# A graph network on one core: half of the sum one-hots of layer 0 made by ScalarE as a relu of one minus a distance

## What was changed

For each quad of the main items, VectorE makes the one-hots of items 0 and 1, and ScalarE those of items 2 and 3: two activations write the absolute distance of a column's number to the edge's place, and one writes relu(1 - distance) for both, into a ring of three pairs. ScalarE makes the pair of quad q + 1 at the start of quad q, ahead of its weighing. Closing one-hots made ahead are now 41 of 49, since the new buffers take the room of six. VectorE's ring holds four one-hots in place of five. In layer 1 a semaphore is shared, and nothing else there changes.

```diff
-READY = W - 2
+READY = W + 3 - 11
...
-        SUM_ROWS, SUM_HOTS, SORT_HOTS = 4, 5, 8
+        SUM_ROWS, SORT_HOTS = 4, 8
+        BY_SCALAR, PAIR_HOTS = 2, 3
+        BY_VECTOR = 4 - BY_SCALAR
+        SUM_HOTS = 2 * BY_VECTOR
...
+        def hot_number(i):
+            q, k = divmod(i, 4)
+            return q * BY_VECTOR + k if i < T else T // 4 * BY_VECTOR + i - T - READY
...
+            def hots_of(q):
+                got.done(e, block_of(4 * q))
+                if q:
+                    e.wait_ge(s_away, 2 * q)
+                for k in range(BY_SCALAR):
+                    i = 4 * q + BY_VECTOR + k
+                    ins = e.activation(away[:, k, :], iota_q[:, 1:P + 1], ACT.Abs, bias=loc_all[:, i:i + 1], scale=-1.0)
+                ins.then_inc(s_away, 1)
+                e.wait_ge(s_away, 2 * q + 1)
+                if q >= PAIR_HOTS:
+                    summed.done(e, 4 * (q - PAIR_HOTS) + 3)
+                e.activation(late_hot[:, q % PAIR_HOTS, :, :], away, ACT.Relu, bias=one_p[:], scale=-1.0)\
+                    .then_inc(s_away, 1)
...
+            hots_of(0)
             for i in range(ITEMS):
+                if i % 4 == 0 and i + 4 < T:
+                    hots_of(i // 4 + 1)
                 for t in slots_at(i):
                     slot(t)
...
                 if j is None:
-                    hot.done(e, i)
+                    if k < BY_VECTOR:
+                        hot.done(e, hot_number(i))
+                        one_hot = sum_hot[:, hot_number(i) % SUM_HOTS, :]
+                    else:
+                        e.wait_ge(s_away, 2 * q + 2)
+                        one_hot = late_hot[:, q % PAIR_HOTS, k - BY_VECTOR, :]
                     added.free(e, i, SUM_BANKS)
...
-                if j is None or j >= READY:
+                if j is not None and j >= READY or j is None and i % 4 < BY_VECTOR:
                     if j is None:
                         got.done(e, block_of(i))
-                    summed.free(e, i, SUM_HOTS)
-                    e.tensor_scalar(sum_hot[:, i % SUM_HOTS, :], iota_s[:, 1:P + 1], loc_all[:, i:i + 1], None,
+                        summed.free(e, i, 8)
+                    else:
+                        summed.done(e, i - SUM_HOTS)
+                    e.tensor_scalar(sum_hot[:, hot_number(i) % SUM_HOTS, :], iota_s[:, 1:P + 1], loc_all[:, i:i + 1], None,
                                     ALU.is_equal).then_inc(hot.sem, 1)
```

More of the change, by code:

```diff
@@ L233, in build @@
         x_t = cut(2 * D).rearrange("p (s k n) -> p s k n", s=2, k=KC)
-        SUM_ROWS, SUM_HOTS, SORT_HOTS = 4, 5, 8
+        SUM_ROWS, SORT_HOTS = 4, 8
+        BY_SCALAR, PAIR_HOTS = 2, 3
+        BY_VECTOR = 4 - BY_SCALAR
+        SUM_HOTS = 2 * BY_VECTOR
+        OPEN_HOTS = SUM_HOTS + PAIR_HOTS * BY_SCALAR + (BY_SCALAR + 1) // 2
+        assert T % 4 == 0 and BT % 4 == 0 and (W - 1) % 4 == 0
         FOUR, FOURS = 4, 3
@@ L256, in build @@
         sum_hot = cut(SUM_HOTS * P).rearrange("p (s n) -> p s n", s=SUM_HOTS)
+        late_hot = cut(PAIR_HOTS * BY_SCALAR * P).rearrange("p (s k n) -> p s k n", s=PAIR_HOTS, k=BY_SCALAR)
+        away = cut(BY_SCALAR * P, BF16).rearrange("p (k n) -> p k n", k=BY_SCALAR)
+        assert cut.at <= OPEN_HOTS * P
         hot_q = cut(FOURS * P * FOUR, F16).rearrange("p (s q k) -> p s q k", s=FOURS, k=FOUR)
@@ L268, in build @@
         apart, vacant = cut(CC), cut(CC)
-        assert cut.at <= SUM_HOTS * P + READY * P
-        close_hot = walk_s[:, SUM_HOTS * P:(SUM_HOTS + READY) * P].rearrange("p (s n) -> p s n", s=READY)
+        assert cut.at <= OPEN_HOTS * P + READY * P
+        close_hot = walk_s[:, OPEN_HOTS * P:(OPEN_HOTS + READY) * P].rearrange("p (s n) -> p s n", s=READY)
         cut = Cut(node_a)
@@ L805, in build @@
         hot, summed, added = (Count(sem(n)) for n in ("s_hot", "s_summed", "s_added"))
+        s_away = sem("s_away")
         SUM_BANKS, SUM_AT, RANK_AT = 3, 2, 5
@@ L1084, in total @@
                 if j is None:
-                    hot.done(e, i)
+                    if k < BY_VECTOR:
[4 more added lines that the diff above has]
+                        one_hot = late_hot[:, q % PAIR_HOTS, k - BY_VECTOR, :]
                     added.free(e, i, SUM_BANKS)
-                    bank, one_hot = SUM_AT + i % SUM_BANKS, sum_hot[:, i % SUM_HOTS, :]
+                    bank = SUM_AT + i % SUM_BANKS
                 else:
@@ L1096, in total @@
                     else:
-                        hot.done(e, i - READY)
-                        one_hot = sum_hot[:, i % SUM_HOTS, :]
+                        hot.done(e, hot_number(i))
+                        one_hot = sum_hot[:, hot_number(i) % SUM_HOTS, :]
                     bank = 6 + j % 2
@@ L1852, in build @@
             "spread", "off", "hot_t", "q", "mul", "score"))
-        x_off_e, x_bias = Count(sem("s_x_off_e")), Count(sem("s_x_bias"))
+        x_bias = Count(sem("s_x_bias"))
         x_tab = [sem("s_x_tab0"), sem("s_x_tab1")]
@@ L2033, in hot_from @@
                                        scale=-1.0)
-                ins.then_inc(x_off_e.sem, 1)
-                x_off_e.done(e, q)
+                ins.then_inc(s_away, 1)
+                e.wait_ge(s_away, 2 * (T // 4) + q + 1)
                 x_sum.free(e, 2 * q + 1, 4)
```

## The program it belongs to

```python
def _L0_gnn_ref(x, edge_index, edge_type, weight, bias):   # x (6250, 256), weight (8, 256, 256)
    row, col = (edge_index[0], edge_index[1])              # 200000 edges
    xt = jnp.einsum('ni,rio->rno', x, weight)
    messages = xt[edge_type, col]
    out = jax.ops.segment_sum(messages, row, num_segments=6250)
    return jax.nn.relu(out + bias)

x = _layernorm(x + _L0_gnn_ref(x, edge_index, edge_type_8, ...), axis=-1)
x = _layernorm(x + _L1_gnn_ref(x, edge_weight1, src, dst, ...), axis=-1)   # attention per edge, then an FFN
```

## Baseline

| | us |
|---|---|
| median of 3 runs | 5070.27 |
| lowest and highest | 5064.96, 5071.27 |
| profiled execution, its own time | 5058.27 |
| its span in the profile | 5056.4 |
| busy in the span: PE, DVE, ACT, POOL | 4207.9 (83%), 4385.6 (87%), 2807.7 (56%), 3206.4 (63%) |

### Its profile

How to read it: one execution, slowest core, us unless ns; L and a number is a source line. 1 busy time by engine, 2 the same in 40 slices (tenths; PEclk the granted TensorE clock), 3 DMA queues, 4 the chain that set the end, 5 groups by cost and what they waited for, 6 DMA issues and landing times. The chain is left out here.

```text
span 5056.4 us, 85970 instructions
## 1 busy us (share of the span) xinstructions
PE 4207.9 (83%) x20459; PEld 3117.5 (62%) x20459; DVE 4385.6 (87%) x11718; ACT 2807.7 (56%) x7582; POOL 3206.4 (63%) x3329
## 2 busy tenths in 40 slices
PE   8887777777777677657999999999999998998998
PEld 3455655565444444434677777777777777776666
DVE  6798988889989887666599999999999999998665
ACT  4875555555545444002577777777777776773222
POOL 2067777777777777777377777777777777770000
PEclk9999999999889988878999999999999999999999
DMA  5234444443333333436777777777777777773000
GB/s 182 99 107 132 138 133 137 140 134 113 104 104 103 102 104 104 132 105 179 225 203 215 215 216 215 216 216 216 216 216 215 216 216 215 216 216 98 7 14 30
DMA packets 312382, 778.98 MB, mean 154 GB/s; under 512 B 75107, under 2 KB 131681, under 8 KB 311889
## 3 DMA queue, kind: packets, MB, share of 16 engines
q0 software_dynamic: 212592, 654.04, 44.6%
q1 hardware_dynamic: 95665, 116.48, 7.2%
q10 hardware_dynamic: 3632, 2.88, 0.2%
HBM read 691.52 MB, written 81.59 MB: 153 GB/s over the span
## 5 line engine op out<-in xcount | busy, mean ns | idle before, releaser
L881 POOL DMA_INDIRECT big<-xt_table,big x1617 | 1573.9, 973 | 736.9 <-issue 452.6
L1924 POOL DMA_INDIRECT big<-kv_table,walk_s x1664 | 1577.5, 948 | 532.1 <-issue 471.0
L1100 PE MATMUL pb<-big,walk_s 128*128 128x256 f32 x3234 | 1088.2, 432 | 313.3 <-DMA big<-xt_table,big 235.8
L927 ACT ACTIVATE walk_s<-walk_s,big 128x128 f16<-128x128 f16 x3136 | 984.3, 398 | 472.7 <-DVE walk_s L1255 472.3
L1345 DVE TENSOR_TENSOR node_a<-node_a,pb 128x256 f32 (+1 forms) x1617 | 673.3, 417 | 320.1 <-PE pb L1100 300.0
L1963 PE MATMUL pb<-big,early 128*128 128x264 f32 x3328 | 833.7, 394 | 99.7 <-issue 82.3
L1100 PEld LDWEIGHTS pb<-big,walk_s 128*128 128x128 f32 x3234 | 565.6, 213 | 430.9 <-DMA big<-xt_table,big 304.1
L1947 PE MATMUL pb<-node_a,late 128*128 x3328 | 809.7, 386 | 1.3 <-issue 0.7
L1963 PEld LDWEIGHTS pb<-big,early 128*128 128x128 f32 x3328 | 595.5, 190 | 220.4 <-issue 121.4
L1010 PE MATMUL pb<-walk_s 128*128 128x256 f16 x1568 | 454.0, 293 | 287.5 <-ACT walk_s L927 263.1
L1947 PEld LDWEIGHTS pb<-node_a,late 128*128 128x128 f32 x3328 | 600.2, 190 | 66.2 <-issue 1.8
(11 more groups left out here) (314 smaller groups left out, 5585.1 us busy)
## 6 DMA issues: line engine op xcount, KB each, us to landing
xt_table<-big SPq DMA_DIRECT2D x98, 512.0 KB
big<-kv_table,walk_s POOLq DMA_INDIRECT x1664
big<-xt_table,big POOLq DMA_INDIRECT x1617
late<-pen_table SPq DMA_DIRECT2D x832, 12.1 KB
kv_table<-big SPq DMA_DIRECT2D x49, 256.0 KB, 3.4
x_store<-big SPq DMA_DIRECT2D x49, 128.0 KB, 3.6
big<-x_store SPq DMA_DIRECT2D x6, 1024.0 KB, 11.8
out<-big SPq DMA_DIRECT2D x48, 128.0 KB
```

What stands on the lines that cost most here:

```text
L881: e.indirect_dma_start(sum_rows[:, q % SUM_ROWS, k, :], None, rows_of, bass.IndirectOffsetOnAxis(ap=idx_all[:, i:i + 1], axis=0))\
L927: ins = e.activation(hot_v[:, t % SORT_HOTS, v, :], hot_q[:, t // FOUR % FOURS, :, t % FOUR], ACT.Copy, scale=part_c[:, t:t + 1])
L1100: e.matmul(pb[:, bank, 0:D], one_hot, sum_rows[:, q % SUM_ROWS, k, :], start=True, stop=True)\
L1924: e.indirect_dma_start(rows[:, q % ROW_RING, k, 0:2 * D], None, kv_table, bass.IndirectOffsetOnAxis(ap=src_i[:, i:i + 1], axis=0))\
```

## Measured

The edit cost 3.1% of the run time.

The changed kernel takes 5226.16 us (median of 8 runs, 5222.55 to 5232.06), the kernel before 5069.34 us in the same series (5064.96 to 5074.86). The ratio is 1.031, with a 95% interval of 1.0299 to 1.0321: 3.1% slower, where 5028 us was forecast. The profiled execution has a span of 5221.5 us, 165.1 us more than before.

A forecast was written before the change was run, and what follows sets the result against it. Layer 0's item loop was taken as paced by GpSimd's gathers, with at most 104 us to win. Two fifths of that, 42 us, was credited to VectorE's relief, giving 5028 us, range 4985 to 5068.

The forecast's parts named there:

- The pace of the gathers: Layer-0 item loop: GpSimd's row gathers pace it, 1.254 us each undisturbed; their 104.3 us of waits cap the gain.
- Where ScalarE's idle time lies: Layer-0 item loop: most of ScalarE's 443 us of new work falls into its 472.3 us idle before weighing.
- VectorE as the loop's limit: Layer-0 item loop: relieving VectorE shortens it by up to 0.6 us a quad, given 42 us in all.
- The sizes of the pieces: ScalarE, each quad: two distances at 0.316 us and one relu at 0.5 us, 1.13 us together, 443 us in all.
- The closing one-hots: Closing one-hots: six compares moved, costing under 2 us.
- The way to the other side: Crowded first 600 items: ScalarE's burst delays weighing, sort lags 0.1 us a tile, gathers stall 25 us: 5095 us; slower 0.12.

## Review

### Why the forecast went the wrong way

**The cause.** The change is 3.1% slower because ScalarE's one-hots stand at the start of a quad, ahead of its weighing. While the table is being made (items 0 to 671), ScalarE stops every sixth item for a product of TensorE, copies it and must then at once weigh the tile that TensorE needs next. A burst of 1.13 us of one-hots in between leaves TensorE idle, up to 2.4 us where it was 1.3. Three bursts fall on two products. The two that come directly or two items behind a copy are lost nearly whole: from copy to copy it takes 8.32 and 8.13 us at full clock, where it took 7.12. The third, ahead of the next copy, is nearly free. Because TensorE idles longer and more often, its mean granted clock over this stage also falls, from 0.97 to 0.92, an estimated 40 to 59 us of the loss. Together it is 1.45 us for each of 112 products, 162 us. Moved to just ahead of ScalarE's wait for the product, the same instructions cost nothing: 5061.45 against 5061.02 us. Made with no reader and no relief of VectorE, they cost the whole loss, 5225.91 us.

**The pace of the gathers** was read rightly: layer 0 ends with them, the loss came through their wait for the sum's matmul (104.3 us before, 254.0 after), and where they keep their own pace, from 1400 us on, ScalarE's 45 us more in each 200 us cost nothing.

**Where ScalarE's idle time lies: the step that failed.** The forecast took 472.3 us of waiting for VectorE's compare from a row over the whole span, and concluded that the new work, just ahead of that wait, would fall into it. Of that wait 408.8 us lay between 1000 and 2000 us, nearly all past the crowded stage; between 400 and 1000 us it was 15.5 us. There ScalarE idled 228.2 us for TensorE's products, at another place in its order. Idle time was there, but work put behind it in the order of an engine can't use it.

**VectorE as the loop's limit** was the second miss. It was busy for 177 of 200 us, and the forecast gave its relief 42 us. With the relief alone, and half of the sums left out, the kernel gained 8 us (ratio 0.9982, 0.9972 to 0.9991): of 46 us that VectorE was less busy between 400 and 1000 us, its adds waited 41 us longer. What held the loop there was the same stop for products. With each product copied one item later and VectorE's work as it was, the kernel before gained 0.8% (ratio 0.9924, 0.9907 to 0.994); with the one-hots moved to ScalarE as well it was 0.9925 (0.9908 to 0.9942), so the relief adds nothing that these intervals can tell.

**The sizes of the pieces** held. Two distances and a relu were put at 1.13 us, and the trace has 1.13 us from the first distance to the next weighing; the relu of 256 columns takes 0.508 us where 0.5 was taken. The Trainium skill, "ScalarE: Activation LUTs", section "What ACT_TABLE_LOAD costs", gives an activation whose bias is a column of 128 values about 280 ns and 0.833 ns a column of its input; by it the distance would take an estimated 387 ns and the relu an estimated 493, and the trace has 390 and 508. The closing one-hots were put under 2 us; no run isolates them, and from the last gather of layer 0 to the first of layer 1 it took 95.1 us where it was 93.4.

**The way to the other side** named the right mechanism, ScalarE's burst delaying the weighing that TensorE waits for, at 0.1 us a tile and 25 us in all. It was 1.45 us in six items, 0.24 us an item, and about 160 us. The size was taken as a small lag beside idle time; it was two of every three bursts, nearly whole, and a lower granted clock, for which the forecast had no term.

### What to carry to other kernels

Before giving work to an engine that idles, list its waits in the stage that limits the time, and put the work in the engine's order directly ahead of the longest wait. Behind it, and ahead of something that others wait for, it is paid nearly in full, here 1.0 to 1.2 us for a burst of 1.13, and more where the engine that waits is then granted a lower clock. A busy share of 88% is no proof of a bottleneck either: where two engines stop for each other once in a few items, the one to mend is that handshake, here by taking the result one item later, worth 0.8% at no cost in instructions.

### What the runs showed of the hardware

The granted clock of TensorE fell along with its work: between 400 and 1000 us it was 0.97 of full speed in the kernel before and 0.92 in the changed one, a mean of the levels of 2.4 and 1.2 GHz, after TensorE had been made to idle longer and more often. With the one-hots moved ahead of the wait it was 0.97 again, so the lower clock followed from the late weighing and is no cause of its own. What it costs shows in two stretches of the changed kernel with the same 32 matmuls from one table product's copy to the next: 8.32 us at a granted clock of 1.00 and 9.91 us at 0.83. TensorE's matmul of 256 columns took 0.27 us at the higher level and 0.42 at the lower:

```profile
877.24 0.42 PE L1042 MATMUL pb<-walk_s 128*97 128x256 f16 x1
881.29 0.27 PE L1042 MATMUL pb<-walk_s 128*97 128x256 f16 x1
```

Of the 162 us lost, an estimated 40 to 59 us are the clock's. The upper bound is the time that 0.92 over 1086.5 us leaves out beyond that of 0.97 over 924.3 us; the lower takes off 1.1 us a product, the loss where the clock stayed at 1.00. No run holds the clock fixed.
